# Issuing four convolution heads between the spill steps instead of after them, in an eight-core ripple-attention and channel-mix layer

**Profiler page.** One profiled execution on the slowest core, in us unless ns is written; L12 is line 12 of the kernel. 1 busy time (PEld: TensorE's weight loads), 2 busy tenths in 40 slices (PEclk: granted clock), 3 DMA queues, 4 the chain that ended last, 5 costly groups with the idle time before them and its releaser, 6 DMA issues.

```text
span 2252.5 us, 32445 instructions; the slowest of 8 cores (2195.1 to 2252.5 us)
## 1 busy us (share of the span) xinstructions
PE 1452.9 (65%) x10400; PEld 820.1 (36%) x10400; DVE 1232.8 (55%) x1968; ACT 739.3 (33%) x976; POOL 117.4 (5%) x137
## 2 busy tenths in 40 slices
PE   0078678686786777877869505565665665748484
PEld 0034323333243333332434303344434453627181
DVE  0166385683874856838747356372626262636253
ACT  0034143142232421422324114252525262625262
POOL 0001001001010010110101000000000000000000
PEclk9999779787898887988969657787888887969697
DMA  8720320322303204122021251413131313131220
GB/s 146 101 84 29 94 85 10 113 75 46 114 29 94 94 1 123 65 72 88 29 85 66 59 143 52 122 29 125 27 122 29 122 30 122 30 108 44 72 70 38
DMA packets 75228, 168.07 MB, mean 75 GB/s; under 512 B 38080, under 2 KB 38208, under 8 KB 69952
## 3 DMA queue, kind: packets, MB, share of 16 engines
q1 hardware_dynamic: 59632, 100.98, 14.8%
q0 software_dynamic: 15440, 65.02, 11.2%
HBM read 113.55 MB, written 67.11 MB: 80 GB/s over the span
## 4 chain that ended last, share of the span: by engine, by line
PE 42%; DMA 18%; DVE 17%; ACT 11%; issue 10%; SPq 1%; DVEq 1%; POOL 0%; ACTq 0%; POOLq 0%
DVE s_cv L281 6%; PE PS L540 5%; PE PS L597 5%; PE PS L568 5%; DMA p_sp<-s_p 3%; PE PS L466 3%; PE PS L889 3%; DMA s_vr<-vt_sp 3%; PE PS L1045 3%; PE PS L1048 3%; PE PS L938 2%; PE PS L893 2%; PE PS L627 2%; PE PS L941 2%; DMA s_p<-p_sp 2%
## 5 line engine op out<-in xcount | busy, mean ns | idle before, releaser
L466 PE MATMUL PS<-s_xnfm,s_wq 128*128 128x512 bf16 x1536 | 404.3, 427 | 106.7 <-ACT s_vh L489 82.0
L281 DVE SCALAR_TENSOR_TENSOR s_cv<-s_vh,s_cw,s_cv 128x512 bf16<-128x512 bf16 x384 | 327.9, 854 | 43.3 <-DVE s_cv L281 3.2
L466 PEld LDWEIGHTS PS<-s_xnfm,s_wq 128*128 128x128 bf16 x1536 | 160.7, 107 | 347.3 <-issue 207.1
L909 DVE RECIPROCAL s_rr<-PS 128x512 f32<-128x512 f32 x64 | 214.9, 3358 | 127.2 <-PE PS L893 127.0
L956 ACT ACTIVATE s_er<-PS,s_con 128x768 bf16<-128x768 f32 (+5 forms) x256 | 226.1, 886 | 164.6 <-PE PS L941 164.2
L938 PE MATMUL PS<-s_q,s_kr 128*128 128x128 bf16 x1288 | 186.6, 230 | 102.3 <-DMA s_q<-q_sp 85.9
L941 PE MATMUL PS<-s_id,s_mlog 128*128 128x128 bf16 x1288 | 187.5, 231 | 0.0
L889 PE MATMUL PS<-s_er,s_vr 128*128 128x128 bf16 x1288 | 119.1, 225 | 100.8 <-ACT s_er L956 67.9
L938 PEld LDWEIGHTS PS<-s_q,s_kr 128*128 128x128 bf16 x1288 | 133.0, 104 | 109.3 <-issue 106.9
L489 ACT CAST s_vh<-PS 128x512 bf16<-128x512 f32 x64 | 37.5, 586 | 317.0 <-DVE carry_v L284 173.0
L941 PEld LDWEIGHTS PS<-s_id,s_mlog 128*128 128x128 bf16 x1288 | 133.6, 104 | 0.0
(11 more groups left out here) (99 smaller groups left out, 1864.0 us busy)
## 6 DMA issues: line engine op xcount, KB each, us to landing
s_xa<-x SPq DMA_DIRECT2D x32, 512.0 KB, 4.4
s_xb<-x SPq DMA_DIRECT2D x32, 512.0 KB, 4.7
p_sp<-s_p POOLq DMA_DIRECT2D x32, 512.0 KB, 4.8
s_p<-p_sp SPq DMA_DIRECT2D x32, 512.0 KB, 9.2
y<-s_p SPq DMA_DIRECT2D x32, 512.0 KB, 3.7
q_sp<-s_qk POOLq DMA_DIRECT2D x8, 1024.0 KB, 4.2
k_sp<-s_qk POOLq DMA_DIRECT2D x8, 1024.0 KB, 4.3
vt_sp<-s_vt POOLq DMA_DIRECT2D x8, 1024.0 KB, 8.8
```

The lines of the kernel that those rows point to most:

```text
L281: cinc(e.scalar_tensor_tensor(s1_cv[:, ch, :], src, s_cw[:, ch, j:j + 1], s1_cv[:, ch, :], ALU.mult, ALU.add))
L466: last = e.matmul(bank(bsel, 0, 512), s1_wq[:, kc, 128 * m:128 * (m + 1)], s1_xnfm[:, kc, 1:513], start=(kc == 0), stop=(kc == 7), skip_gr ...
L909: cinc(e.reciprocal(s2_rr[:, 512 * half:512 * half + 512], PS[:, 512 * (6 + half): 512 * (6 + half) + 512]))
```

**Timings so far.**

| | before |
|---|---|
| time, median of 3 runs | 2249.39 us (2248.7 to 2256.82) |
| time of the profiled execution | 2254.05 us |
| its span (slowest core, core 6) | 2252.5 us |
| spans of the 8 cores | 2195.1 to 2252.5 us |
| mean granted TensorE clock, core 6 | 0.821 |
| busy, TensorE matmul / VectorE / ScalarE / GpSimd | 1452.9 / 1232.8 / 739.3 / 117.4 us |
| VectorE L281 (conv multiply-add), x384 | 327.9 us, 854 ns mean; 750 min, 752 median, 1625 max |
| VectorE L718 (first step of a `pas_fn` tile) | first at 252.6, last at 1300.8 us |
| DMA `p_sp<-s_p` x32, issue to landing | 512 KB each, 4.8 us median |

**Task.**

```python
def attn(x):                                  # H=8 heads, d=128
    q, k, v = split(x @ Wqkv)
    sc   = q . k[pos - {0,1,2,4,...,4096}] / sqrt(d)   # invalid: -inf
    tele = softmax(sc) . v[pos - {0,1,2,4,...}]
    conv = causal depthwise conv of v, 7 taps, weights conv_w (per channel)
    fq, fk = elu(q) + 1, elu(k) + 1
    low  = fq @ (fk^T v) / (fq . sum(fk) + 1e-6)
    return x + (tele + conv + low) @ Wo

def ffn(x):
    xr = mu_r*x + (1-mu_r)*x_prev;  xk = mu_k*x + (1-mu_k)*x_prev
    return sigmoid(xr @ W_r^T) * (relu(xk @ W_k^T)**2 @ W_v^T)
```

**Change tried.** The four heads' convolutions are the same operations on the same data. They are issued at other places in VectorE's list: head 4 after the second tile (`rt == 1`), head 5 after the third, heads 6 and 7 after the fourth. No other engine's list changes.

```diff
             W("gpsimd", (lambda st, rt, g=g: lambda e: e.dma_start(
                 out=p_sp[st, :, rt, :], in_=s1_p[:, rt % 2, :]))(st, rt),
                 waits=[("dve", pas_arr[rt]), ("d_p", 16 * g)], inc="d_p", amt=16)
-        for ch in (4, 5, 6, 7):
-            emit_conv_head(st, ch)
+            if rt == 1:
+                emit_conv_head(st, 4)
+            if rt == 2:
+                emit_conv_head(st, 5)
+            if rt == 3:
+                emit_conv_head(st, 6)
+                emit_conv_head(st, 7)
         pas_last[st] = pas_arr[3]
         p_spilled[st] = pl.val["d_p"]
         W("gpsimd", (lambda st: lambda e: e.dma_start(out=cv_sp[st], in_=s1_cv[:]))(st),
```

**Estimate beforehand.** VectorE was taken to set the pace at each stage's end: 80.4 us of waits, less 5 to 8 us uncovered, gives about 73; less 5 more, 68; 2249 - 68 is about 2181 us, 8 times in 10 between 2160 and 2210.

**Outcome.** The kernel now needs 3.6% less time.

The kernel after takes 2170.79 us (median of ten runs) against 2250.85 us of the kernel before, measured beside it: ratio 0.9643, 95% interval 0.9625 to 0.9662. The profiled execution took 2174.9 us; its slowest core is core 4, where that of before was core 6.

What follows compares the result with a forecast made beforehand.

Steps and rivals of the forecast that it cites:

- two waits for spills: VectorE idle before a stage's third and fourth tile, 6.25 and 4.16 us; claimed to lie on the path to the end.
- The waits that the trace put down to a matmul: Four sweep 1 waits, 21.6 us, counted as spills too; with 58.8 us in 12 cases, 80.4 us in 16.
- two losses: Taken off the 80.4 us: 5 to 8 us of longer waits left uncovered, and 5 us where the layernorm meets transfers earlier.
- 5 to 8 us of the longer waits uncovered: Sweep 1: a head of 5.74 us fills most of each wait; the longer waits leave 5 to 8 us in all.
- loads of x and spills of q met earlier: At the layernorm, which then meets a load of x or the spill of q earlier: 5 us taken off the gain.
- The last stage gained too: Last stage: claimed to gain as well, since sweep 2's loads wait for the convolution's spill; no size given.
- TensorE's idle time behind the copies: TensorE's projections at the stage's end idle behind copies of v; claimed able to shrink, so TensorE should not stop the gain.
- The way to a slower time: Moved multiplies beside spills take 1625 ns each instead of 752: 84 us more, about 2263 us; chance of slower 0.02.

**Why the prediction was right.**

**What bounds the stage.** The prediction said that VectorE sets the pace at the end of each stage, that it stands idle in two waits for spills, and that these waits lie on the path to the end. That held. In the kernel before, the chain of work that ended last runs through these spills (7.6 and 5.8 us in one stage), then through the heads, the layernorm and the mixing. On core 6 the stretch from the first tile to the next stage's mixing took 56.3 to 58.2 us in the six full stages and takes 46.8 to 47.4 us now, while the rest of the stages kept its 753 us in sum. The main cause of the measured 80 us is VectorE's idle time before the third and fourth tile: 80.4 us on the slowest core before, 2.7 us on the slowest core after, and 0 to 2.7 us on all eight. With head 4 alone moved, the mean core waited 48.2 us less than before and its sweep 1 was 47.7 us shorter (ratio 0.978, 0.9697 to 0.9856).

**The waits that the trace put down to a matmul.** Of the 80.4 us the trace put down 21.6, in four waits, to a matmul; the prediction counted them as waits for spills. That was right: in these four cases too, the spill landed 0.1 us before the tile began, and with the heads moved they went with the others. A matmul that the step does not wait for was only the last thing seen to end.

**The sum.** 2181 us was forecast, 2170.8 measured. The gain was put together from 80.4 us of waits less two losses, 68 us in all; 80 us were measured. Two terms of loss were too large. The prediction left 5 to 8 us of the longer waits uncovered; 0.5 us are left on core 6. It took 5 us off for loads of x and spills of q met earlier; the wait for x grew from 5.1 to 7.8 us on core 6. With these sizes the sum is 80.4 - 0.5 - 2.7 = 77 us; sweep 1 of core 6 became 79.2 us shorter (1072.8 to 993.6). The last stage gained too, as was said: the convolution's last spill, behind which sweep 2's loads stand, lands 37.2 us after that stage's first tile on core 6, before 51.3.

**Why the slowest core gained more than the mean.** The mean core had 71.5 us of such waits before and 1.3 us after, and gained 70.9 us of span. The waits had differed from core to core, 61.5 to 80.4 us, and the slowest cores were those that waited long; with the waits covered, sweep 1 differs by 9.7 us between cores instead of 25.3, in one execution each. In the executions compared for which each core's span is on record (six before, ten after) the slowest core stood 13 to 24 us above the mean of the eight before, 10 to 16 us after. So the waits of the profile's slowest core were nearer to the gain of the slowest core than those of the mean core.

**TensorE and the copies of v.** The prediction named TensorE's idle time behind the copies, and said that it can shrink. For most of the gain this is a result of the shorter list, not its cause. With heads 6 and 7 in the two waits and heads 4 and 5 at the end, the copy for head 4 waited 11.7 us, and the kernel took 0.967 of the time before (0.9615 to 0.9724), the same gain within the interval, though in the stage compared that copy came 1.2 us later after the first tile than in the kernel before. The sweep 1 of that kernel was 7.5 us longer on the mean core than with the change, so the early end of heads 4 and 5 may be worth about a tenth of the gain. With all four heads after the second tile, they ended some 4 us earlier than with the change, and the ratio was 0.978, since VectorE then waited 29.6 us for loads of x and sweep 2's first loads came later. The earlier end of the heads does not set the time for the most part; the moment when VectorE's list reaches and gets through the layernorm and the mixing does.

**The clock.** The mean granted TensorE clock in sweep 1 was 0.82 before and 0.85 after, on the slowest cores. It explains no gain: the part of the stages with TensorE's long products took 753.3 and 753.2 us on core 6, and the gain in the other part is as long as VectorE's waits were.

**The way to a slower time.** The prediction feared that the moved multiplies would run at 1625 ns instead of 752 beside the spills. Six of them take 5.03 us in the first wait, as they did after the fourth tile, so the feared 84 us did not come. (On top of the forecast it gives 2181 + 84 = 2265 us; the prediction wrote 2263.) The spills land in 4.2 to 4.9 us in the median over the cores, before in 3.8 to 4.9. The page SBUF — State Buffer of the Trainium skill (section SBUF: two separate sides) warns that a DMA issued by GpSimd can stall while VectorE runs an operation in a 2-port performance mode; no such stall shows in these times.

**What the wait held.** The prediction spoke of spills alone. Two loads of x stood behind the same waits: with four buffers for the partial sum, and the heads left in place, VectorE still waited 38.5 us on the slowest core, all of it for x, and the ratio was 0.980 (0.9749 to 0.9856). Work put into the wait covers both; a buffer takes away only the first.

**What to carry to other kernels.**

Where the engine that sets the pace waits in its own program order for a transfer, look in the same list for later work that is ready, and put as much of it into each wait as the wait is long; the gain is the wait on the slowest core, not the moved work. Putting in more than the wait holds delays what the waiting step itself starts: with all four heads in the first wait, two spills slid onto the next loads of x and the last stage's spills landed later, and about 30 of the 80 us were lost (ratio 0.978 instead of 0.964). Before buying buffers instead, look for a second transfer that lands behind the first.

**What the runs showed of the hardware.**

The 1625 ns of some multiplies have a plain place in the trace. VectorE's and then GpSimd's timeline of the kernel after, while GpSimd squares its tiles:

```profile
492.81 8.93 DVE L281 SCALAR_TENSOR_TENSOR s_cv<-s_vh,s_cw,s_cv 128x512 bf16<-128x512 bf16 x6
```

```profile
493.24 1.22 POOL L580 TENSOR_TENSOR s_xr<-s_xr 128x512 bf16<-128x512 bf16 x1 [0.69 <-ACT s_xr L576]
494.97 1.04 POOL L580 TENSOR_TENSOR s_xr<-s_xr 128x512 bf16<-128x512 bf16 x1 [0.51 <-ACT s_xr L576]
```

GpSimd works through eight such products meanwhile, of which two are shown. Six multiplies take 8.93 us beside GpSimd's products and 5.03 us beside a DMA that GpSimd has issued. The page SBUF — State Buffer of the Trainium skill (section Who interferes with whom) says that a VectorE instruction with two SBUF inputs contends with a GpSimd instruction that reads SBUF; the trace agrees, with 1.49 us for one multiply instead of 0.84, gaps included.

A 512 KB transfer's time depended on what else was under way: the spill of the partial sum took from 2.9 to 8.1 us in the kernel after, and the layernorm's loads of x went from 4.7 to 7.7 us in the median when three spills were bunched beside some of them (all four heads after the second tile, slowest cores). One such load took 9.1 us when it started 1 us behind the 1 MB spill of the convolution (all four heads after the second tile), and 4.7 us when it started 3 us behind it (the kernel after).
